# Expert units of the first mixture layer placed among the next attention's steps

## The edit

Of the 16 units of q=3, the first seven stay ahead of the attention q=4 (two, one and four in the three parts of `rest`), and the last nine go one each into its steps 0 to 8, which all run in `head(4)`; there were thirteen ahead of it and three behind its first two steps. In steps 0 to 8 the scores of a step are fed in that step, not one step ahead; step 9 feeds two. The end of q=3 and the normalisation and projection of q=5 so come behind step 8 and among steps 9 to 11, where they came behind step 1 and among steps 2 to 8. The slot order follows. The four buffers of weighed tokens move to the half of `pT` that q=4 uses later, and three weight loads for the last layer go behind the bias loads.

```diff
--- before.py
+++ after.py
@@ -50,6 +50,9 @@
 UNITS3 = 16
 
 
+BESIDE = 9
+
+
 LAGS = {0: (3, 5, 6, 8), 2: (3, 5, 8, 10)}
 
 
@@ -74,11 +77,9 @@
         if lag < k <= 2 * n + lag and k > first:
             yield "collect", *unit(s, k - lag - 1)
 
-        ahead = s == 2
-        if k == 0 and ahead:
-            yield "feed", *unit(s, 0)
-        if k + ahead < 2 * n:
-            yield "feed", *unit(s, k + ahead)
+        for i in range(k + (s == 2 and k > BESIDE), k + (s == 2 and k >= BESIDE) + 1):
+            if i < 2 * n:
+                yield "feed", *unit(s, i)
         if k < 2 * n:
             yield "scores", *unit(s, k)
         if s == 0 and 2 <= k < 2 * n + 2:
@@ -119,14 +120,19 @@
 
 
 def head_steps(q):
+    if q == 4:
+        for k in range(BESIDE):
+            yield from steps(2, k, k + 1)
+            yield "expert", 3, 16 - BESIDE + k
+        return
     k0 = q % 2 * UNITS[q // 2]
-    return steps(q // 2, k0, k0 + 2)
+    yield from steps(q // 2, k0, k0 + 2)
 
 
 def rest_steps(q, part):
     s, n = q // 2, UNITS[q // 2]
     if q % 2 == 0:
-        cuts = (2, 4, 6, n) if s == 0 else (2, 5, 8, n)
+        cuts = (2, 4, 6, n) if s == 0 else (BESIDE, BESIDE + 1, BESIDE + 2, n)
     else:
         first = tail_end(s)
         cuts = (first, first + 2, first + 4, second_tail(s))
@@ -187,8 +193,10 @@
 LEAD = 3
 
 
-def rest_units(part):
-
+def rest_units(q, part):
+
+    if q == 3:
+        return (range(0, 2), range(2, 3), range(3, 16 - BESIDE))[part]
     return (range(0, 5), range(5, 10), range(10, 13))[part]
 
 
@@ -314,8 +322,16 @@
                 keys += _s_uses3(12, where)
             for where in (0, 1, 2):
                 keys += _s_uses3(13, where)
+        if q == 3:
+            keys += [(3, i) for i in range(16 - BESIDE + LEAD)]
+            for what, b, n in head_steps(4):
+                if what == "feed":
+                    keys.append((b, n))
+                if what == "expert" and n + LEAD < 16:
+                    keys.append((b, n + LEAD))
+            continue
         n = {"attn": UNITS.get(q // 2), "moe0": 16, "lowrank": 2, "attn2": 1, "fp8": 0, "attn3": 0, "moe3": F3N}[kind(q)]
-        keys += [(q, i) for i in range(n)]
+        keys += [(q, i) for i in range(n) if (q, i) not in keys]
     return keys
 
 
@@ -454,8 +470,8 @@
         qs = [early[:, 2 * i:2 * i + 2].rearrange("p i h c -> p (i h c)").bitcast(BF16).rearrange(
             "p (a c) -> p a c", a=8) for i in range(2)]
 
-        weighed = [pT[:, i // 2, 10 + 4 * (i % 2):14 + 4 * (i % 2), :].rearrange("p a c -> p (a c)").rearrange(
-            "p (i c) -> p i c", i=2) for i in range(4)]
+        weighed = [pT[:, 1, 4 * i:4 * i + 4, :].rearrange("p a c -> p (a c)").rearrange("p (i c) -> p i c", i=2)
+                   for i in range(4)]
         gates0 = rexp[:, :, :].rearrange("p i c -> p (i c)").bitcast(BF16).rearrange("p (i c) -> p i c", i=2)
         lg = sb("lg", [128, TILES, 32])
         lsel = sb("lsel", [128, TILES, 32])
@@ -710,15 +726,15 @@
             stack_keys(1)
             stack_keys(3)
             stack_queries(4)
-            sp.wait_ge(o_full, O_USE[3, 0] + 1)
-            for name, dst in (("w1T", w1T), ("w3T", w3T), ("w2T", w2T)):
-                load(name, dst, t[name])
             for i in range(BR, 8):
                 if i == BR + 2:
                     stack_queries(5)
                 old = i - BR
                 wait_s_read(sp, 4 + old // TILES, 4 * (old % TILES) + 3)
                 load_bias(i)
+            sp.wait_ge(o_full, O_USE[3, 0] + 1)
+            for name, dst in (("w1T", w1T), ("w3T", w3T), ("w2T", w2T)):
+                load(name, dst, t[name])
             sp.wait_ge(am_ready, 2)
             load("pair_sel", pair_sel.bitcast(U16), t["pair_sel"])
             stack_queries(12)
@@ -918,6 +934,10 @@
                         if n == 0 and layer(q) > 0 and q % 2 == 0:
                             wait_stacked(pe, ("k", layer(q)))
                         scores(q, n)
+                    elif what == "expert":
+                        expert_unit(q, n)
+                        if n + LEAD < 16:
+                            spread(q, n + LEAD)
                     elif what == "transpose":
                         turn_probs(q, n)
                     elif what == "turn sums":
@@ -1169,7 +1189,7 @@
                         begin_experts(q)
                         pe.wait_ge(loaded["sq"], 16)
                         pe.wait_ge(loaded["rows"], 16)
-                    for n in rest_units(part):
+                    for n in rest_units(q, part):
                         expert_unit(q, n)
                         if n + LEAD < 16:
                             spread(q, n + LEAD)
@@ -1227,7 +1247,7 @@
                 elif k == "attn":
                     run_steps(tail_steps(q))
                 elif k == "moe0":
-                    for n in range(13, 16):
+                    for n in range(13, 16) if q == 2 else ():
                         expert_unit(q, n)
                     key = ("fin", q)
                     bank = begin_t(key)
@@ -1415,6 +1435,8 @@
                 for what, q, n in events:
                     if what == "scores":
                         maxima(q, n)
+                    elif what == "expert" and n + LEAD < 16:
+                        weigh(q, n + LEAD)
                     elif what == "normalise":
                         reciprocals(q, n)
                     elif what == "sums":
```

## What the kernel has to compute

```python
x = x + jnp.tanh(g_ffn[0]) * _L0_ffn_ref(_layernorm(x, axis=-1), L0_ffn_router_w, L0_ffn_expert_weights)
x = x + jnp.tanh(g_xattn[1]) * _L1_xattn_ref(_layernorm(x, axis=-1), ctx_1024, ctx_1024, fside_Bx16xSxS2_0, mask_BxS2_bk0, ...)
```

## Baseline

| what | value |
|---|---|
| time, median of 3 runs | 585.85 us (580.42 to 587.21) |
| the profiled execution: its own time, its span | 584.34 us, 582.4 us |
| PE (TensorE matmul) busy | 423.6 us, 73% |
| DVE (VectorE) busy | 277.8 us, 48% |
| ACT (ScalarE) busy | 202.5 us, 35% |
| granted TensorE clock, mean | 0.794 |
| chain that ended last | PE 54%, DVE 17%, ACT 11%, issue 8%, DMA 6% |

### Its profile

How to read it: one execution, slowest core, us unless ns; L and a number is a source line. 1 busy time by engine, 2 the same in 40 slices (tenths; PEclk the granted TensorE clock), 3 DMA queues, 4 the chain that set the end, 5 groups by cost and what they waited for, 6 DMA issues and landing times.

```text
span 582.4 us, 5449 instructions
## 1 busy us (share of the span) xinstructions
PE 423.6 (73%) x1740; PEld 222.5 (38%) x1740; DVE 277.8 (48%) x674; ACT 202.5 (35%) x644; POOL 55.3 (10%) x52
## 2 busy tenths in 40 slices
PE   3968876998996556775789948512549878586796
PEld 3668864554442234443443325311111122232332
DVE  2453437337656467565422244364665334345243
ACT  1547634241000288784743321000003454131211
POOL 4034471110000000000000010010000000000000
PEclk9989989999998785866685775555555989597889
DMA  8940000220004358330000000004040000000000
GB/s 285 344 117 1 0 2 0 56 62 0 1 0 90 122 159 194 88 87 1 1 1 1 0 0 1 0 7 83 7 92 3 2 4 1 0 0 0 19 1 18
DMA packets 31942, 26.91 MB, mean 46 GB/s; under 512 B 2434, under 2 KB 30291, under 8 KB 31780
## 3 DMA queue, kind: packets, MB, share of 16 engines
q1 hardware_dynamic: 30296, 25.75, 16.6%
q10 hardware_dynamic: 1618, 0.82, 0.5%
HBM read 23.86 MB, written 2.58 MB: 45 GB/s over the span
## 4 chain that ended last, share of the span: by engine, by line
PE 54%; DVE 17%; ACT 11%; issue 8%; DMA 6%; POOL 2%; SPq 1%; POOLq 0%; DVEq 0%; ACTq 0%
PE psO L1055 9%; ACT probs L1851 6%; PE psS L1080 5%; PE psO L1097 3%; DMA parts_scratch<-parts 3%; PE psT L846 3%; PE psS L1043 2%; PE psO L863 2%; PE psS L823 2%; DVE xn L1364 2%; POOL rstd L2078 2%; PE psT L1183 2%; ACT pT L1738 2%; DMA early<-parts_scratch 2%; PE psS L940 2%
## 5 line engine op out<-in xcount | busy, mean ns | idle before, releaser
L1851 ACT ACTIVATE probs<-scores_sb,negmax 128x154 f32<-128x154 f32 x136 | 61.3, 559 | 59.3 <-DVE negmax L1394 50.6
L1055 PE MATMUL psO<-pT,experts 128*128 128x512 f32 x128 | 63.2, 623 | 0.0
L1549 DVE TENSOR_TENSOR pT<-psS,xnT 128x1024 f32<-128x1024 f32 x32 | 38.6, 1223 | 31.6 <-PE psS L1043 28.6
L2078 POOL TENSOR_TENSOR rstd<-vareps,expo 128x4 f32<-128x4 f32 x16 | 16.1, 1008 | 370.3 <-DVE vareps L1359 370.3
L846 PE MATMUL psT<-const,probs 128*128 128x128 f32 x192 | 39.2, 339 | 4.6 <-ACT pT L1738 4.3
L1080 PE MATMUL psS<-xnT,experts 128*128 128x512 f32 x72 | 37.4, 650 | 0.0
L940 PE MATMUL psS<-keyed,early 113*128 113x308 bf16 x64 | 19.6, 424 | 23.8 <-DMA early<-parts_scratch 14.9
L1435 DVE TENSOR_REDUCE negmax<-psS 128x4 f32<-128x616 f32 x32 | 24.2, 795 | 25.8 <-PE psS L940 25.2
L1738 ACT ACTIVATE xnT<-psT 128x512 f32<-128x512 f32 x16 | 9.6, 600 | 77.3 <-PE psT L1157 77.3
L846 PEld LDWEIGHTS psT<-const,probs 128*128 128x128 f32 x192 | 31.9, 214 | 8.3 <-ACT pT L1738 7.7
L1055 PEld LDWEIGHTS psO<-pT,experts 128*128 128x128 f32 x128 | 24.6, 198 | 22.5 <-issue 19.4
(11 more groups left out here) (256 smaller groups left out, 722.7 us busy)
## 6 DMA issues: line engine op xcount, KB each, us to landing
bias<-in_fside SPq DMA_DIRECT2D x8, 1232.0 KB, 7.5
early<-parts_scratch SPq DMA_DIRECT2D x28, 128.0 KB, 4.0
experts<-in_w_exp SPq DMA_DIRECT2D x1, 2048.0 KB, 11.3
parts_scratch<-parts SPq DMA_DIRECT2D x12, 128.0 KB, 2.3
sq<-in_sq SPq DMA_DIRECT2D x1, 704.0 KB, 12.6
phi<-in_phi SPq DMA_DIRECT2D x1, 616.0 KB, 11.6
experts<-in_w1T SPq DMA_DIRECT2D x1, 576.0 KB, 4.1
experts<-in_w3T SPq DMA_DIRECT2D x1, 576.0 KB, 5.1
```

The source lines that it names most:

```text
L1055: last = mm(psO[:, :], w_exp0[:, e, :], weighed[n % 4][:, i, :], start=e == 0, stop=e == E0 - 1)
L1549: v.tensor_tensor(weighed[n % 4], src, xnT[q % 2][:, :].unsqueeze(1).broadcast_to([128, 2, HT]), ALU.mult).then_inc(s_free[S_USE[q, n][0]], 1)
L1851: last = a(probs[:, ring, :, g], src[:, g, 0:SK], ACT.Exp, bias=negmax[:, ring, g:g + 1], accum_out=totals[:, g:g + 1])
L2078: g.tensor_tensor(rstd[:, :], vareps[:, :], expo[:, :], ALU.pow).then_inc(rstd_ready, 1)
```

## Measured

Change in run time: -1.0%.

The changed kernel takes 579.53 us (median of 20 runs, 575.65 to 583.10), the kernel before on the same chip 585.41 us: a ratio of 0.990, with a 95% interval of 0.988 to 0.992, or 5.9 us less. The profiled execution took 577.68 us, its span is 575.8 us. The forecast was 577.3 us, between 569.5 and 584.0.

The account below looks back on a forecast made before the run. End waits were taken to be bound in turn by TensorE's expert units, the queries' way through memory and ScalarE's exponentials. Unit 9 12 us earlier, less 3.5 us, gave an 8.5 us gain: 577.3 us, between 569.5 and 584.0.

Parts of the forecast that it names:

- The early start: Second attention's query projection: at about 159.5 us, queries landing at about 172, 14 us earlier, all but 3 us of transfers covered.
- The steps beside a unit: Attention steps with an expert unit: 2.7 to 3.5 us each on TensorE, nine taking about 29 us, to 201.
- Attention unit 9: Second attention, behind expert output, addition and normalisation: starts near 208 us instead of 220.25, 12 us earlier.
- What is given back: Second half's projection and split, now behind unit 9, with four steps instead of seven for transfers: 3.5 us charged.
- Nothing later changes: Rest of the kernel behind the moved block: no further change, so the 8.5 us gain stays.
- The way to slower: Nine steps at a clock of one half, about 6 us each: 25 us more, about 602 us; slower had chance 0.10.

## Afterwards

### Why the prediction was right, and which step was mis-sized

**The main cause.** The change made the kernel 5.9 us faster (ratio 0.990, 0.988 to 0.992) because the query projection of the second attention stands behind three expert units of the second half instead of ten. So its result's way through memory, on which the first scores waited, begins 14.5 us earlier. The kernel before with that alone, ten units behind the projection and none among the attention's steps, took 578.78 us, a ratio of 0.990 (0.987 to 0.994): all of the gain. The changed kernel with its nine units among the steps but the projection behind all seven units ahead of them took 588.21 us, 1.008 (1.004 to 1.012) of the time before. Filling the attention's steps with expert units is not where the time came from.

Below, units of the attention are counted from 0, and a unit begins with its bias addition on VectorE; the lead is how much earlier the changed kernel's traced execution is at some point than that of the kernel before.

**The early start: right.** The prediction put the projection at about 159.5 us, the landing of the queries at about 172, and the rest of the transfers not covered at 3 us. The trace shows 158.93, 172.02 and a wait of 3.46 us. The sum of a unit's length (2.14 us) and of the 12.6 us from projection to scores was enough for that.

**The steps beside a unit: right in the mean, not in the parts.** Forecast were 2.7 to 3.5 us a step and nine steps until 201 us. The last expert unit began at 199.72 and lasted 1.88, until 201.6, with steps of 3.01 us where TensorE ran without a break. The first step was missed: behind the wait the clock was 0.59 over 7 us, and attention units 0 and 1 began at 172.75 and 178.16 us, 5.4 us apart. So was the eighth, of 5.2 us, in which TensorE waited 2.44 us for ScalarE. That the mean, 3.3 us, still fell into the forecast was luck in part: the price of 1.4 us for scores and transposes came from a stretch of the kernel before with a granted clock of 0.70, which was counted as eleven units but holds nine, and other work of TensorE for 2.3 us. The two errors cancel; at a clock of 1.00 the price was about 0.9 us.

**Attention unit 9: nearly.** Forecast near 208 us, it began at 209.03, because the end of the expert layer, the addition and the normalisation hold VectorE up as before, and ScalarE's copy of the expert output stands behind the exponentials of step 8 in its order: from the last expert unit's end it is 7.4 us, before 5.9.

**What is given back: mis-sized.** The prediction took the lead at unit 9 (12 us) and charged 3.5 us for the block of the second half's projection and split, which the new order moves behind that unit. The lead was 11.2 us at units 9 and 10, and at unit 11 it was 224.58 - 218.98 = 5.6 us, so the charge was 5.6. The reason given was that the old steps, with ScalarE busy most of the time, hid some of the block. They did not hide enough of it to count: in the kernel before, the units around it, 7 and 8, were 5.99 us apart, units 8 and 9 only 1.54. In the changed kernel the units around it, 10 and 11, are 8.14 us apart: VectorE waits 1.89 us for TensorE's transposes, which waited for ScalarE, and 0.95 us for the projection, which took 1.92 us instead of 1.02, at a granted clock of 0.50 from 212 to 219 us. ScalarE's idle time of 4.85 us there follows from that. So the lead at unit 9 compared a kernel that had paid for the block with one that had not. Forecast was a gain of 8.5 us, measured 5.9.

Putting that projection two steps later did not win it back: the ratio to the kernel before was 0.998 (0.995 to 1.001), VectorE waited 6.08 us for TensorE's projection, and the queries then came 1.84 us too late for TensorE.

**Nothing later changes: not so in the traced execution.** The lead was 6.7 us at the end of the first half's attention, 10.1 us some 200 us later and 6.65 us at the last residual addition. Stretches with the same work ran at other granted clocks, 0.70 against 0.63 in one of 66 to 69 us, then 0.85 against 0.90 in the last one; why, no run here shows. So that 5.6 us at unit 11 is so near to the 5.9 us of the whole is luck in part. In the kernel with the early projection alone the lead, likewise over the kernel before, stays between 6.0 and 6.2 us from the end of the first half's attention on.

**Where the rest of the 14 us went.** From the first scores to unit 11's bias addition the kernel before needs 224.58 - 186.00 = 38.6 us, the changed kernel 218.98 - 172.02 = 47.0: that stretch, which now holds nine units instead of three and the slow first step, has grown by 8.4 us. Of 14.0 us, 5.6 are left. In the kernel with the early projection alone, six more of the units stand ahead of the scores, where they hide all of the transfers. Its traced execution was 1.0 us late before the edit acts. Without that it starts its scores at 181.3 us, 9.3 us later than the changed kernel, and has unit 11 at 219.2 us, 0.2 us behind; the ratios of the two, both 0.990, cannot be told apart.

**The way to slower: real, but not for this order.** The prediction named a clock of one half in the nine steps, 6 us a step, as the strongest way to a slower kernel, at about 602 us. The changed kernel ran them at a granted clock of 1.00 from 179 us on. With the scores fed one step ahead, also beside the units, scores and spreads meet in the same slots, TensorE waits 2.02 us for VectorE in each of six steps, the clock is 0.74 over those steps, a step takes 6.3 to 6.9 us, and the kernel takes 597.01 us, a ratio of 1.023 (1.017 to 1.028). Within this order, feeding each step's scores in that step is worth the difference to 0.990, some 19 us.

### What to carry to other kernels

When a producer (here a projection) starts a long way through memory, look first at what stands ahead of it in its engine's order; moving that work behind it can be the whole gain, and a smaller edit than weaving the work into the next stage. Read a lead where both orders have done the same work: a block that moves from one side of the point to the other makes the lead too large by its length. Two uses of one ring of slots must be ordered so that neither waits for the other's reader in every step.

### What the hardware showed that was not expected

With the scores fed one step ahead, TensorE waited 2.02 us once in each of six steps of 6.3 to 6.9 us, and expert units of 1.88 us took 3.3 to 3.6 us, at a granted clock of 0.74 over 44 us. In one of these steps the clock was 1.00 over the scores and transposes behind the wait, 0.54 over the 3.6 us from the unit's start on, and 0.98 over the next 2.5 us. From attention unit 0 to unit 7 VectorE's bias additions were 40.6 us apart instead of 21.8 in the changed kernel; six waits make 12.1 us of the 18.8 more, and slower units most of the rest. The Trainium skill's page "TensorE: Matmul & The Clock Gate", section "A second HAM failure mode: psum-queue depth-cycling", tells of short idle spells between groups of matmuls that make the clock go back and forth between its two levels; the trace of that run agrees, with 1.00, 0.54 and 0.98 in one step.

A single such wait is less certain. In the changed kernel TensorE waited 2.44 us for ScalarE in step 7 and the unit behind took 1.88 us; with the projection put back behind all seven units it waited 2.45 us at the same place and the unit took 3.36 us. Through both waits the granted clock was 1.00; over the unit it was 1.00 in the first and 0.54 in the second. What decides between the two no run here shows. Timeline of the first, then of the second:

```profile
196.54 0.29 PE L856 MATMUL psM<-const,probs 128*104 128x128 f32 x1 [2.44 <-ACT pT L1760]
...
197.15 1.88 PE L1075 MATMUL psO<-pT,experts 128*128 128x512 f32 x4
```

```profile
204.39 0.29 PE L856 MATMUL psM<-const,probs 128*104 128x128 f32 x1 [2.45 <-ACT pT L1760]
...
205.00 3.36 PE L1075 MATMUL psO<-pT,experts 128*128 128x512 f32 x4
```
